# State-space stage: four convolution buffers, the gated rows' scale applied behind the output product, and one power for both norms

### What does this kernel compute?

```python
def _layernorm(x, axis=-1, eps=1e-05):
    m = jnp.mean(x, axis=axis, keepdims=True)
    v = jnp.var(x, axis=axis, keepdims=True)
    return (x - m) / jnp.sqrt(v + eps)
...
x = x + _L0_attn_b_ref(_layernorm(x, axis=-1), ...)      # the SSM layer
...
h = _rmsnorm(hidden_states, ln1_w)                       # second norm of the same rows
zxbcdt = h @ W_in
...
conv = sum((xp[:, k:k + l, :] * conv_w[k] for k in range(D_CONV))) + conv_b   # 4 taps, 512 channels
xBC = jax.nn.silu(conv)
...
y = _rmsnorm(y * jax.nn.silu(z), norm_w)                 # the gated rows
h = y @ W_out
h = res + h
res2 = h
h = _rmsnorm(h, ln2_w)
h = jax.nn.silu(h @ w1) * (h @ w3) @ w2
return res2 + h
```

### Which lines change?

Four things change. The convolution writes into four buffers in place of two, so no convolution of a batch waits for a Silu of the same batch; on VectorE the convolutions 2 and 3 now run back to back, and the feed-forward steps of the places c1, c2 and c3 come behind both. On ScalarE, c1 comes behind the second Silu, c2 and c3 behind the fourth. The gated rows are turned as they are, before the place `norm`; their factor `rq` is applied when W_out's product is added to `xh` (each row of the product has one factor), as two 128x256 multiply-adds for each half in place of one 128x512 add. The 24 throwaway transposes that TensorE had ahead of the step sizes are gone. The two norms ahead of W_in, 1/sqrt(var + eps) and then the RMS norm's root of what that gives, become two powers of var in one GpSimd instruction, with the product folded in: (var + eps)^-0.5 and (var (1 + eps) + eps^2)^-0.5; for the first batch that instruction now lies behind the stage border, where it was in front of it.

```diff
@@ -1315,8 +1315,6 @@
                         pool.indirect_dma_start(
                             y, bass.IndirectOffsetOnAxis(ap=rows_of(e)[:, t, D:DW].bitcast(U32), axis=0),
                             eo[:, e % 2, t, :], None, bounds_check=B * S - 1, oob_is_err=False).then_inc(returned[e % 2], 16)
-                if ahead is not None:
-                    ahead.powers(pool, 0)
 
             @block.scalar
             def _(act):
@@ -1583,14 +1581,12 @@
                             combine(t)
                         dve.wait_ge(combined, TB)
                         ahead.row_stats(dve, X, TB - 1)
-                        ahead.first_rows(dve, 0)
+                        ahead.variances(dve, 0)
                     evacuate(u)
                     for t in COMBINE_AFTER.get(u, ()):
                         combine(t)
                 if ahead is not None:
                     ahead.dve(dve)
-                    ahead.first_rows(dve, 1)
-                    ahead.first_rows(dve, 2)
 
             @block.tensor
             def _(pe):
@@ -1716,13 +1712,13 @@
         self.cap = m.sb("cap", [P, P])
         self.weight = m.sb("weight", [P, TILES])
         self.stats = m.sb("stats", [P, TILES, 6])
-        self.nhalf, self.rows_of_all = m.sb("nhalf", [P, TILES]), m.sb("rows_of_all", [P, 3, TILES])
-        self.mean, self.rstd, self.rr = (self.rows_of_all[:, i, :] for i in range(3))
-        self.tot, self.mdif, self.m2, self.qv, self.m2e, self.ve, self.rstd2, self.var, self.v2, self.r1 = (
-            m.sb(n, [P, TILES]) for n in ("tot", "mdif", "m2", "qv", "m2e", "ve", "rstd2", "var", "v2", "r1"))
+        self.nhalf2, self.rows_of_all = m.sb("nhalf", [P, 2, TILES]), m.sb("rows_of_all", [P, 3, TILES])
+        self.nhalf, self.mean = self.nhalf2[:, 0, :], self.rows_of_all[:, 0, :]
+        self.squares = m.sb("squares", [P, 2, TILES])
+        self.tot, self.mdif, self.m2, self.qv, self.m2d, self.var = (
+            m.sb(n, [P, TILES]) for n in ("tot", "mdif", "m2", "qv", "m2d", "var"))
         self.rows_done = m.sem("rows_done")
-        self.stat, self.rstd_ready, self.r1_ready, self.nhalf_set = (
-            m.sem("stat"), m.sem("rstd_ready"), m.sem("r1_ready"), m.sem("nhalf_set"))
+        self.stat, self.factors_ready, self.nhalf_set = m.sem("stat"), m.sem("factors_ready"), m.sem("nhalf_set")
         width = KD * (PROJ + D)
         in_out, self.split, self.split_proj = m.pair("in_out", [P, width]), {}, split_proj
         for n, at, w in (("win", 0, PROJ), ("wout", KD * PROJ, D)):
@@ -1753,9 +1749,10 @@
     PARTS = ((0, TB), (TB, TILES))
 
     def variances(self, dve, part):
-        at, stat, (lo, hi) = 12 * part, self.stat, self.PARTS[part]
-        s, (tot, mdif, m2, mean, qv, m2e, ve, var) = self.stats[:, lo:hi, :], (
-            v[:, lo:hi] for v in (self.tot, self.mdif, self.m2, self.mean, self.qv, self.m2e, self.ve, self.var))
+        at, stat, (lo, hi) = 9 * part, self.stat, self.PARTS[part]
+        s, (tot, mdif, m2, mean, qv, m2d, var, of_row, of_both) = self.stats[:, lo:hi, :], (
+            v[:, lo:hi] for v in (self.tot, self.mdif, self.m2, self.mean, self.qv, self.m2d, self.var,
+                                  self.squares[:, 0, :], self.squares[:, 1, :]))
         dve.wait_ge(self.rows_done, hi)
         dve.tensor_tensor(tot, s[:, :, 1], s[:, :, 4], ALU.add).then_inc(stat, 1)
         dve.tensor_tensor(mdif, s[:, :, 1], s[:, :, 4], ALU.subtract).then_inc(stat, 1)
@@ -1763,40 +1760,22 @@
         dve.wait_ge(stat, at + 3)
         dve.tensor_scalar(mean, tot, 0.5, None, ALU.mult).then_inc(stat, 1)
         dve.scalar_tensor_tensor(qv, mdif, 0.25, mdif, ALU.mult, ALU.mult).then_inc(stat, 1)
-        dve.tensor_scalar(m2e, m2, 1.0 / D, EPS, ALU.mult, ALU.add).then_inc(stat, 1)
+        dve.tensor_scalar(m2d, m2, 1.0 / D, None, ALU.mult).then_inc(stat, 1)
         dve.wait_ge(stat, at + 6)
-        dve.tensor_tensor(ve, qv, m2e, ALU.add).then_inc(stat, 1)
+        dve.tensor_tensor(var, qv, m2d, ALU.add).then_inc(stat, 1)
         dve.wait_ge(stat, at + 7)
-        dve.tensor_scalar(var, ve, -EPS, None, ALU.add).then_inc(stat, 1)
-
-    def normalized(self, dve, part):
-        at, stat, (lo, hi) = 12 * part, self.stat, self.PARTS[part]
-        rstd, rstd2, var, v2 = (v[:, lo:hi] for v in (self.rstd, self.rstd2, self.var, self.v2))
-        dve.wait_ge(self.rstd_ready, part + 1)
-        dve.tensor_tensor(rstd2, rstd, rstd, ALU.mult).then_inc(stat, 1)
-        dve.wait_ge(stat, at + 9)
-        dve.tensor_tensor(v2, var, rstd2, ALU.mult).then_inc(stat, 1)
-        dve.wait_ge(stat, at + 10)
-        dve.tensor_scalar(v2, v2, EPS, None, ALU.add).then_inc(stat, 1)
-
-    def factors(self, dve, part):
+        dve.tensor_scalar(of_row, var, EPS, None, ALU.add).then_inc(stat, 1)
+        dve.tensor_scalar(of_both, var, 1.0 + EPS, EPS * EPS, ALU.mult, ALU.add).then_inc(stat, 1)
+
+    def set_up(self, pool):
+        pool.memset(self.nhalf2[:, :, :], -0.5).then_inc(self.nhalf_set, 1)
+
+    def powers(self, pool, part):
         lo, hi = self.PARTS[part]
-        dve.wait_ge(self.r1_ready, part + 1)
-        dve.tensor_tensor(self.rr[:, lo:hi], self.rstd[:, lo:hi], self.r1[:, lo:hi], ALU.mult).then_inc(self.stat, 1)
-
-    def first_rows(self, dve, step):
-        (self.variances, self.normalized, self.factors)[step](dve, 0)
-
-    def set_up(self, pool):
-        pool.memset(self.nhalf[:, :], -0.5).then_inc(self.nhalf_set, 1)
-
-    def powers(self, pool, part):
-        at, (lo, hi) = 12 * part, self.PARTS[part]
         pool.wait_ge(self.nhalf_set, 1)
-        pool.wait_ge(self.stat, at + 7)
-        pool.tensor_tensor(self.rstd[:, lo:hi], self.ve[:, lo:hi], self.nhalf[:, lo:hi], ALU.pow).then_inc(self.rstd_ready, 1)
-        pool.wait_ge(self.stat, at + 11)
-        pool.tensor_tensor(self.r1[:, lo:hi], self.v2[:, lo:hi], self.nhalf[:, lo:hi], ALU.pow).then_inc(self.r1_ready, 1)
+        pool.wait_ge(self.stat, 9 * (part + 1))
+        pool.tensor_tensor(self.rows_of_all[:, 1:3, lo:hi], self.squares[:, :, lo:hi], self.nhalf2[:, :, lo:hi],
+                           ALU.pow).then_inc(self.factors_ready, 1)
 
     def dve(self, dve):
 
@@ -1837,7 +1816,7 @@
         ht_h, ht_l = m.pair("ht", [P, KD, S])
         ft_h, ft_l = m.pair("ft", [P, KD, S])
         cv = sb("cv", [P, NF, S + 4])
-        ca = reuse(2, S)
+        ca = reuse(NF, S)
         xc = sb("xc", [P, NF, S])
         sz = reuse(TB, D)
         small = [sb(f"dt{i}", [P, TB, 2]) for i in range(16)]
@@ -2002,6 +1981,7 @@
 
             @block.gpsimd
             def _(pool):
+                proj.powers(pool, 0)
                 proj.powers(pool, 1)
 
                 def row(b):
@@ -2064,9 +2044,10 @@
                                        ACT.Silu).then_inc(z_out, 1)
                     for f in range(NF):
                         act.wait_ge(conv, 4 * (NF * b + f + 1))
-                        act.activation(xc[:, f, :], ca[:, f % 2, :], ACT.Silu, bias=conv_b[:, f:f + 1]).then_inc(conv_out, 1)
-                        if f > 1:
-                            fill(f"c{f - 1}")
+                        act.activation(xc[:, f, :], ca[:, f, :], ACT.Silu, bias=conv_b[:, f:f + 1]).then_inc(conv_out, 1)
+                        if f == 1:
+                            fill("c1")
+                    fill("c2")
                     fill("c3")
                     for i, o in enumerate((xtm, btm)):
                         act.wait_ge(tm_filled, 2 * b + i + 1)
@@ -2186,16 +2167,13 @@
                 def convolution(r, f):
                     dve.wait_ge(feat_out, NF * r + f + 1)
                     n = 4 * (NF * r + f)
-                    if f >= 2:
-                        dve.wait_ge(conv_out, AHEAD + NF * r + f - 1)
-                    else:
-                        dve.wait_ge(conv_out, AHEAD + NF * r)
-                    dve.tensor_scalar(ca[:, f % 2, :], cv[:, f, 0:S], conv_w[:, f, 0:1], None,
+                    dve.wait_ge(conv_out, AHEAD + NF * r)
+                    dve.tensor_scalar(ca[:, f, :], cv[:, f, 0:S], conv_w[:, f, 0:1], None,
                                       ALU.mult).then_inc(conv, 1)
                     for j in range(1, 4):
                         dve.wait_ge(conv, n + j)
-                        dve.scalar_tensor_tensor(ca[:, f % 2, :], cv[:, f, j:j + S], conv_w[:, f, j:j + 1],
-                                                 ca[:, f % 2, :], ALU.mult, ALU.add).then_inc(conv, 1)
+                        dve.scalar_tensor_tensor(ca[:, f, :], cv[:, f, j:j + S], conv_w[:, f, j:j + 1],
+                                                 ca[:, f, :], ALU.mult, ALU.add).then_inc(conv, 1)
 
                 def combine(b):
 
@@ -2211,7 +2189,7 @@
                 def row(b, fill, first, last):
                     d0 = 11 * b
                     if first:
-                        dve.wait_ge(proj.stat, 12)
+                        dve.wait_ge(proj.factors_ready, 1)
                         current(0)
```

(35 more changed lines are left out.)

### What does the profiler show before the change?

One profiled execution on the slowest core, in us unless ns is written; L12 is line 12 of the kernel. 1 busy time (PEld: TensorE's weight loads), 2 busy tenths in 40 slices (PEclk: granted clock), 3 DMA queues, 4 the chain that ended last, 5 costly groups with the idle time before them and its releaser, 6 DMA issues. The chain is left out here.

```text
span 989.1 us, 17498 instructions
## 1 busy us (share of the span) xinstructions
PE 861.8 (87%) x6544; PEld 699.3 (71%) x6544; DVE 626.6 (63%) x1532; ACT 444.5 (45%) x971; POOL 242.6 (25%) x319
## 2 busy tenths in 40 slices
PE   6688988989999889999675979979979798899994
PEld 5444444544545579999664879979979697799994
DVE  4768968877777455455588657657666464464555
ACT  2446766656787453333241442452443232443331
POOL 3013812841884123222110100100100100142220
PEclk9769999999999999999976979999989799899998
DMA  9700730760486091383170000000000002923815
GB/s 266 249 1 1 295 113 1 291 250 2 161 333 269 4 355 45 126 312 123 47 303 0 1 1 2 1 0 0 0 1 1 1 1 82 412 93 124 303 40 181
DMA packets 46493, 118.49 MB, mean 120 GB/s; under 512 B 5892, under 2 KB 28572, under 8 KB 42064
## 3 DMA queue, kind: packets, MB, share of 16 engines
q1 hardware_dynamic: 43344, 109.44, 30.7%
q0 software_dynamic: 3072, 8.03, 2.2%
HBM read 69.96 MB, written 47.87 MB: 119 GB/s over the span
## 5 line engine op out<-in xcount | busy, mean ns | idle before, releaser
L719 DVE TENSOR_REDUCE attn_nm<-banks 128x2 f32<-128x1024 f32 x128 | 154.2, 1218 | 35.6 <-PE banks L918 35.1
L575 ACT ACTIVATE attn_pt<-banks 128x512 f32<-128x512 f32 x256 | 139.4, 597 | 31.2 <-PE banks L940 28.3
L940 PE MATMUL banks<-attn_qp,attn_kp 64*128 64x512 f32 x256 | 104.8, 477 | 5.9 <-ACT attn_pt L575 4.8
L918 PE MATMUL banks<-attn_kp,attn_qp 64*128 64x512 f32 x256 | 92.1, 482 | 8.8 <-DVE attn_nm L719 5.8
L1235 ACT ACTIVATE moe_sil<-banks 128x256 f32<-128x256 f32 (+1 forms) x96 | 36.7, 382 | 130.6 <-PE banks L67 130.0
L65 PE MATMUL banks<-ssm_ft_hi,ssm_w_hi 128*128 128x256 f32 x256 | 79.0, 308 | 15.8 <-DVE ssm_work L1921 15.6
L955 PE MATMUL banks<-attn_pt,attn_v 128*32 128x256 f32 x1024 | 82.9, 399 | 6.8 <-ACT attn_ot L564 6.8
L1245 DVE TENSOR_TENSOR moe_hid<-moe_sil,banks 128x256 f32<-128x256 f32 (+1 forms) x96 | 40.2, 419 | 67.2 <-ACT moe_sil L1235 66.9
L940 PEld LDWEIGHTS banks<-attn_qp,attn_kp 64*128 64x128 f32 x256 | 43.6, 192 | 47.3 <-ACT attn_pt L575 25.4
L2011 POOL TENSOR_TENSOR ssm_rq<-ssm_ms,proj_nhalf 128x4 f32<-128x4 f32 x8 | 11.7, 1459 | 261.7 <-DVE ssm_ms L2308 261.7
L66 PE MATMUL banks<-ssm_ft_lo,ssm_w_hi 128*128 128x256 f32 x256 | 75.7, 296 | 0.0
(11 more groups left out here) (352 smaller groups left out, 2556.8 us busy)
## 6 DMA issues: line engine op xcount, KB each, us to landing
moe_expert_hi<-split_experts SPq DMA_DIRECT2D x14, 704.0 KB, 6.5
moe_expert_lo<-split_experts SPq DMA_DIRECT2D x14, 704.0 KB, 7.6
attn_raw<-in_wexp SPq DMA_DIRECT2D x18, 544.0 KB, 4.6
split_experts<-split_first_hi SPq DMA_DIRECT2D x5, 1088.0 KB, 6.7
split_experts<-split_first_lo SPq DMA_DIRECT2D x5, 1088.0 KB, 8.9
moe_expert_hi<-split_experts SPq DMA_DIRECT2D x14, 384.0 KB, 8.3
moe_expert_lo<-split_experts SPq DMA_DIRECT2D x14, 384.0 KB, 9.2
split_experts<-split_second_hi SPq DMA_DIRECT2D x4, 1088.0 KB, 6.7
```

The lines of the kernel that those rows point to most:

```text
L575: act.activation(pt[:, T % 3, a, :], ps_sc[:, a % 2, :], ACT.Exp, scale=HD ** -0.5).then_inc(exp_done, 1)
L719: dve.tensor_reduce(nm[:, qt, 2 * i:2 * i + 2], ps_ring[:, ring.slot(name), :, :], AX_X, ALU.max, negate=True).then_inc(emptied["dve"], 1)
L918: ins = pe.matmul(o[:, half, :], qp[rows, i, at:at + P], kp[rows, i // 2, :], start=True, stop=True)
L940: pe.matmul(ps_sc[:, a % 2, :], kp[rows, g, P * kt:P * (kt + 1)], qp[rows, 2 * g + a // 2, :], start=True, stop=True).then_inc(sc_filled, 1)
```

### What were the times without the change?

| | |
|---|---|
| median of 3 runs (lowest, highest) | 998.56 us (997.11, 998.94) |
| the profiled execution, and its span | 990.87 us, 989.1 us |
| busy in the span: PE, DVE, ACT, POOL | 861.8 (87%), 626.6 (63%), 444.5 (45%), 242.6 (25%) us |
| state-space stage | from about 492 to 835 us of the span |
| PE busy in 568 to 622 us (a batch's first part) | 48.19 of 54 us, granted clock 0.91 |
| PE busy in 622 to 645 us (its tail) | 22.69 of 23 us, granted clock 0.93 |
| PE busy in 776 to 800 us (tail of the last batch) | 19.58 of 24 us, granted clock 0.79 |
| one add of W_out's product to `xh` (L2328), 128x512 | 0.69 us |
| two multiply-adds of 128x256 (L2205), on SBUF | 0.87 us |

### Faster or slower?

Faster: a run takes 3.5% less time than it did.

The kernel after takes 961.24 us, median of 4 runs (958.84 to 962.37). The kernel before takes 997.84 us beside it, median of 4 (991.91 to 998.94). The ratio is 0.965, with a 95% interval of 0.9627 to 0.9673: 3.5% faster. The forecast was 981.5 us with a range of 975 to 990, so the gain was about twice what I gave it.

A forecast was written before the change was run, and what follows sets the result against it. TensorE was taken to set the pace wherever feed-forward steps fill the state-space stage; 13 + 4.5 + 4 - 2 = 19.5 us at best, taken as 17 us, gave 981.5 us, range 975 to 990.

The forecast's parts named there:

- Step 1: Convolutions: with four buffers both run in the gap; 4 us of 4.5 back in batches 1 to 3, 1 in batch 0.
- Step 2: Batches 0 to 2: the 1.09 us turn leaves the stretch before the product; 1.3 to 2 us each, 4.5 in all.
- the clock as the way to a slower time: Without 24 throwaway transposes, four tails' clock could fall from 0.93 towards 0.79: 16 us, time 1004 us; chance of slower 0.06.
- Step 3: Last batch: of 4.72 us before the turn, the turn's 1.97 us and 1.41 us behind it, 4 us saved.
- Step 4: Path to the second norm: scaled adds cost at most 0.87 us against 0.69, about 0.3 us a batch, 1 us.
- Step 5: Stage border: power of about 1.6 us before the first batch, VectorE leaving up to 2 us earlier; 1 us of loss.
- Step 6: Whole forecast: some of the 19.5 us gain comes back as waits of feed-forward tiles elsewhere, so 17 us is taken.

### Why was the forecast half the gain?

**The main cause.** The kernel became faster by 3.5% (997.84 to 961.24 us), and about two thirds of that is the convolution part: four buffers together with the feed-forward steps moved behind both convolutions. Before, convolution 2 stood 4.13 us on VectorE until a Silu freed its buffer, and TensorE waited twice for hidden tiles that VectorE made behind the convolutions 2 and 3. Put into the old kernel alone, it took 23.6 us off (993.53 to 969.96 us, ratio 0.976, 0.9695 to 0.9826). In the traces the stretch from the chunk sums to the decay factors falls from 21.83, 20.60 and 22.58 us to 14.07, 15.16 and 15.18 us in batches 1 to 3. The two halves only work together: buffers alone gave 10.4 us (983.47 against 993.88 us). The new kernel with only two buffers took 984.07 us, as much as with the output-product part alone (983.79 us; 9.8 and 9.7 us less than the old kernel beside each), so the order without the buffers gave nothing.

**Step 1: "I take back 4 us of the 4.5" in batches 1 to 3, and 1 us in batch 0.** This is the step that failed. The mechanism was right, the size was wrong: in the stretches of batches 1 to 3 it was 20.6 us in place of 12. In batch 0 it was 1.9 us in place of 1, but with the convolution part alone only 0.87 us; the other 1 us there came with the rest of the change, as VectorE's busy time in the stretch fell from 10.96 to 10.26 us without the old steps of the norms. Two things were left out of the 4 us a batch.

First, I took the two idle times of TensorE for hidden tiles, 3.09 and 1.43 us, as the wait. But the twelve matmuls between them ran at half the clock, and so hid part of the second wait. The timeline of the kernel before shows it; the first number is the start, the second the time of one matmul:

```profile
579.08 0.42 PE L66 MATMUL banks<-ssm_ft_lo,ssm_w_hi 128*128 128x256 f32 x1
579.29 0.42 PE L67 MATMUL banks<-ssm_ft_hi,ssm_w_lo 128*128 128x256 f32 x1
...
581.22 0.41 PE L67 MATMUL banks<-ssm_ft_hi,ssm_w_lo 128*128 128x256 f32 x1
```

The twelve took 2.8 us, from 578.83 to 581.63, with 0.21 us from one start to the next. At full clock it is 0.12 us, and the twelve take 1.7 us: in the old kernel with four buffers and the old order they did, and there the idle time behind them was 2.54 us and not 1.43. The second wait was therefore about 1.1 us longer than its idle time says. Counted from the copy of the chunk sums, TensorE began the work behind the second wait 15.2 us in, and the same work 9.9 us in after the change: 5.3 us, not 4. An experiment bears that out. With the waits kept and TensorE filled by throwaway transposes the clock stood at 1.00, and the stretches took 19.49, 20.59 and 21.04 us, 5.4, 5.4 and 5.9 us more than after the change. That makes 16.7 of the 20.6 us the wait itself.

Second, I put no price on the clock behind the wait. The window of the kernel before right behind the second wait reads, with the clock in the third column from the end:

```profile
584.00:586.00 2.00, 2.00 (x11) 2.00 (x10) 0.01 (x1) 0.00 (x0) 0.00 (x0) 0.50 0.00 0
```

TensorE is busy without a gap, but at 1.2 GHz and not 2.4, so it did 11 matmuls in 2 us where about 17 go at full clock. That followed on the idle stretch ahead of 578.83 us. The filled kernel shortened the three stretches by 2.3, 0.0 and 1.5 us, 3.9 us in sum; in the one that gained nothing the half clock had ended before the second wait did, so it cost nothing there. Its total time, 991.3 against 993.53 us (0.9933 to 1.0007), is not told apart from no change. The Trainium skill, "TensorE: Matmul & The Clock Gate", Part 1: The HAM clock gate, says of this engine: "the default state is throttled, and activity releases the throttle"; it names two levels, half rate and full. The rows of this stretch agree, with 0.50 behind the idle time and 1.00 once it was filled with work of no use; the last section has one place where the clock fell with TensorE busy.

**Step 2: 1.3 to 2 us for each of the first three tails, 4.5 us in all, as the turn of the gated rows moves out of them.** Wrong in sign. A tail is the stretch from the mean square of the gated rows to the next batch's copy of the chunk sums. The three tails grew from 72.40 to 73.68 us in sum. The turn did leave the stretch, but in batches 0 and 2 the clock fell further there, from 0.99 to 0.85 and from 0.93 to 0.86; only in batch 1, at 0.93 on both sides, was there a gain, 0.84 us, and that too is under the 1.3 us. With the output-product part alone (983.79 us) the clock fell in the first of the three only, and they took 24.79, 23.64 and 23.66 us, so the fall in batch 2 does not follow from this part alone. I had named the clock as the way to a slower time, at 4 us in each of four tails. The last tail never had the throwaway transposes, so only three could lose them; two of them did fall, and were 1.5 and 0.7 us longer for it, net of the gain. With the 24 throwaway transposes put back the tails took 24.78, 24.92 and 24.91 us against 24.81, 23.64 and 25.23, and the whole kernel 961.76 us, not told apart from the 961.24 without them. They are 1.28 us of plain work where the clock is equal, and pay for themselves where they lift it; taking them out was neither the gain nor a real loss.

**Step 3: 4 us in the last tail.** The direction was right, the size was not: 18.39 us became 11.75, 6.64 us less. I counted idle time and one turn; the clock rose from 0.72 to 1.00 over the whole tail, and TensorE's busy time fell from 14.50 to 10.73 us. With the output-product part alone the same tail was 11.81 us, at 1.00.

**Step 4: the adds that scale W_out's product, "at most 0.87 us against 0.69".** Right in size: a pair takes 0.88 us against 0.69, the bound that I had used.

**Step 5: 1 us lost at the border.** Wrong in sign, by little: the power takes 1.67 us, as forecast, but the stage opens 2.1 us earlier, and the factors are copied at 491.50 us against 491.91. The second power, 4.17 us from 512.17, ends at 516.34, in the middle of convolution 1, as forecast.

**Step 6: 2.5 us taken off, for gains that return as other waits.** This failed too: nothing returned. Behind the shortened stretches TensorE was already the limit: it was busy for 30.94 of 31.77 us in batch 1 between the decay factors and the mean square of the gated rows, and these stretches are 113.95 us in sum over the four batches before and 113.77 after.

**What stays open.** The medians differ by 36.6 us and the spans of the two profiled executions by 29.8, since the one profiled before the change (990.87 us) lies 7 us under its median and the one after 0.5 us over. The kernel before varies by more than the kernel after: 988.11 to 1001.24 us in 19 runs, with a clock of 0.923 to 0.938 in the mean of the span, against 958.84 to 962.37 us and 0.945 to 0.948 in 4. A kernel that loses clock in many short waits may vary for that reason, but only one execution of each has a trace here, so this is argued and not shown. Nor is it shown where the rest of the 9.7 us comes from that the output-product part takes off alone; its tails account for 6.9. The joined powers of the two norms were never run alone, so that they are worth little is read only from the 0.61 us up to the first copy of the chunk sums and the 1 us in batch 0. Why the clock falls in some tails and not in others is open.

### What carries over to other kernels?

Idle time of the limiting engine can understate what a wait costs: where TensorE runs at half clock between two waits, part of the second hides in it, so measure from a fixed instruction to the start of the work that waits, and ask when that work could have begun. Read the granted clock of the stretch behind each wait, not only of the wait. And when a buffer is freed earlier, look at what the engine does next: here more buffers gave 10 us and the new order without them nothing, but both together 24.

### What did the runs show of the hardware that I had not expected?

GpSimd's power of a 128-partition tensor costs 1.04 us for 4 values a partition, 1.67 for 8, 2.27 for 12 and 4.17 for 24. These four fit an estimate of 0.4 us and 0.157 us for each value of a partition. One power of 24 values took less than the two of 12 that it replaced (2.27 and 2.44 us) by 0.5 us.

TensorE's clock also fell with no idle time in front. In the kernel with the throwaway transposes put back, first batch, two windows one behind the other read:

```profile
544.00:547.00 3.00, 3.00 (x24) 2.87 (x24) 0.41 (x3) 0.21 (x1) 0.00 (x0) 1.00 0.02 5
547.00:550.00 3.00, 3.00 (x14) 2.80 (x14) 0.00 (x0) 0.60 (x1) 0.00 (x0) 0.54 0.00 0
```

TensorE is busy through all of both, and the clock is 1.00 in the first and 0.54 in the second. In front of the fall, from 543.37 to 547.06 us, stand the 24 step-size products (128x2 each) and four products of 128x512. What brings it about was not tried.
